# Eight-layer kernel on one core: the third layer's tail, the sign layer and the fifth layer as one order of work over token chunks

### Which function is being tuned?

```python
# layer 2, its end
g = o * sigmoid(gate)
rms = sqrt(mean(gg * gg, per head) + EPS)
return (gg / rms * norm_w) @ wo
# layer 3, the sign layer: w is +1 or -1 by a table of booleans
h = s0 * (concat([x, -x]) @ w0)      # 256 -> 512
h = relu(h) * 2
h = s1 * (h @ w1)                    # 512 -> 512
h = relu(h) * 2
h = s2 * (h @ w2)                    # 512 -> 128
# layer 4: every head has one token, softmax is 1: out = (x @ wv) @ wo.T, with biases
# layer 5, its router
scores = sigmoid(x @ router_w.T)     # 128 -> 64, then groups and top 8
```

### What does the change do?

The state loop of layer 2, layers 3 and 4 and the layernorm and router of layer 5 are written as one hand-ordered list of steps per engine, each step for one chunk. Gate, rms and output steps of the first chunks stand inside the last nine of the 32 loop iterations. Relu is read from PSUM twice: by ScalarE, which writes the high part, and by VectorE, which writes the low part by one instruction, max(x, 0) minus the high part. The scales of the sign layer are folded into signs of the matrices and one factor sigma; the last sign matrix is centred, so that its centring product goes away. The sign matrices are made by ScalarE inside the loop. Router products have the tokens as the stationary side, so that they come out as tokens by experts; the sigmoid is applied on that. The router of layer 7 takes this form too. The rest of the kernel stays the same. The core of the diff ("..." where lines are left out):

```diff
-CENTRED = (1, 2, 4, 6)
...
+CENTRED = (1, 2, 3, 4, 6)
...
+ROOTS += [("rms", 2, 0), ("post", 2, 0), ("rms", 2, 1), ("rms", 2, 2), ("pre", 3, 0), ("post", 2, 1), ("post", 2, 2),
+          ("pre", 3, 1), ("rms", 2, 3), ("pre", 3, 2), ("post", 2, 3), ("pre", 3, 3)]
+SETTLED = len(ROOTS)
+ROOTS += [("post", 3, 0), ("pre", 4, 0), ("post", 3, 1), ("post", 4, 0), ("pre", 4, 1), ("pre", 5, 0), ("post", 3, 2),
+          ("post", 4, 1), ("pre", 4, 2), ("pre", 5, 1), ("post", 3, 3), ("post", 4, 2), ("pre", 4, 3), ("pre", 5, 2),
+          ("post", 4, 3), ("pre", 5, 3)]
...
+CENTRE_BANKS = (1, 2, 1, 3) + (1, 3) * 4
+COMB_BANK = 2
...
+def root_bank(k):
+
+    if k < FRONT_ROOTS:
+        return ROOT_BANKS[k % 2]
+    return 0 if k < SETTLED else (2, 0)[k % 2]
...
-        sign0, sign1, sign2 = parts[:, 6, 0:512], parts[:, 7, 0:2048], parts[:, 6, 512:1024]
-        hid1 = [parts[:, k, 0:T] for k in (2, 3)]
-        hid2 = [parts[:, k, 0:T] for k in (4, 5)]
+        sign0, sign2 = parts[:, 6, 0:512], parts[:, 6, 1024:1536]
+        hid1 = [[parts[:, k, 0:T] for k in pair] for pair in ((2, 3), (0, 1))]
+        hid2 = [parts[:, k, 0:T] for k in (10, 11)]
+        comb_rhs = g[:, 12, 0:1040].rearrange("p (k n) -> p k n", k=8)
+
...
+            def root_of(kind, layer, c):
+
+                k = root(kind, layer, c)
+                pe.wait_ge(s["sq_pool" if kind == "pre" else "sq_act"], square_count(kind, layer, c))
+                if k == FRONT_ROOTS:
+                    pe.wait_ge(s["og_ready"], 1)
+                else:
+                    pe.wait_ge(s["root_read"], k if k < SETTLED else k - 1)
+                if k == SETTLED:
+                    pe.wait_ge(s["comb_ready"], 2)
+                mm(ps[:, root_bank(k), :], W(2, "head_mean") if kind == "rms" else averaging, y[:, cols(c)])\
...
+            def first(c, m):
+
+                pe.wait_ge(s["x_split"], c + 1)
+                if c == 0:
+                    pe.wait_ge(s["signed"], 2)
+                else:
+                    pe.wait_ge(s["a2_split"], 4 * (c - 1) + m + 1)
+                in_parts(ps[:, 4 + m, :], sign0[:, m * 128:m * 128 + 128],
+                         (x_hi[:, cols(c)], x_lo[:, cols(c)])).then_inc(s["a1_bank"], 1)
...
+            def second(c, m):
+
+                for k in range(4):
+                    if m == 0:
+                        pe.wait_ge(s["a1_split"], 4 * c + 4 if k == 0 else 4 * c + k + 1)
+                    last = in_parts(ps[:, 4 + m, :], sign1(k)[:, m * 128:m * 128 + 128],
+                                    tile_of(hid1[c % 2], k), k == 0, k == 3)
+                last.then_inc(s["a2_bank"], 1)
...
+            def third(c):
+
+                bank = centre_free(3, c)
+                pe.wait_ge(s["signed"], 3)
+                for k in range(4):
+                    pe.wait_ge(s["a2_split"], 4 * c + k + 1)
+                    last = in_parts(bank, sign2[:, k * 128:k * 128 + 128], tile_of(hid2, k), k == 0, k == 3)
+                last.then_inc(s["centred"], 1)
...
+            def router(layer, n_experts, c):
+
+                pe.wait_ge(s["w_loaded"], 16 * (layer + 1))
+                h(layer, c)
+                for a in range(c * TILES, (c + 1) * TILES):
+                    last = mm(turned(a, n_experts), normed[:, a * P:(a + 1) * P], W(layer, "router"))
+                last.then_inc(s["sc_bank"], 1)
+
+            def router5(c):
+                pe.wait_ge(s["a2_split"], 4 * (CHUNKS - 1) + 1 + c // 2)
+                router(5, 64, c)
...
+                if k == 26:
+                    wo(0)
+                if k == 31:
+                    wo(1)
...
+            root_of("post", 2, 1)
+            wo(2)
             sum_heads(8 * CHUNKS - 1)
-            variance("rms", 0, W(2, "head_mean"))
-            for c in range(CHUNKS):
-                pe.wait_ge(s["nrm_ready"], c + 1)
-                mm(ps[:, c, :], wo_normed, G(5, c)).then_inc(s["centred"], 1)
-            boundary(2)
-
-
-            pe.wait_ge(s["setup_done"], SETUP["f_setup"])
-            pe.wait_ge(s["x_ready"], x_at(3) + CHUNKS)
-            pe.wait_ge(s["h_ready"], h_at(3) + CHUNKS)
-
-            def in_parts(o, w, x, start=True, stop=True):
-
-                mm(o, w, x[0], start, False)
-                return mm(o, w, x[1], False, stop)
-
-            def first(c):
-                pe.wait_ge(s["fx_split"], c + 1)
-                pe.wait_ge(s["a1_relu"], 4 * c)
-                for m in range(4):
-                    in_parts(ps[:, m, :], sign0[:, m * 128:m * 128 + 128],
...
+            third(3)
+            root_of("post", 3, 3)
+            attend(2)
+            root_of("post", 4, 2)
+            root_of("pre", 4, 3)
+            router5(1)
+            root_of("pre", 5, 2)
+            attend(3)
+            router5(2)
+            root_of("post", 4, 3)
+            root_of("pre", 5, 3)
+            router5(3)
+
 
...
-                for c in range(CHUNKS):
-                    h(layer, c)
-                    mm(ps[0:n_experts, c, :], W(layer, "router"), H(c)).then_inc(s["lg_bank"], 1)
+                if layer == 7:
+                    pe.wait_ge(s["sel_loaded"], 16)
+                    for c in range(CHUNKS):
+                        router(layer, n_experts, c)
                 pe.wait_ge(s["x_ready"], x_at(layer) + CHUNKS)
-                for c in range(CHUNKS):
-                    pe.wait_ge(s["lg_ready"], CHUNKS * order + c + 1)
...
+            def rstd_back(kind, layer, c):
+
+                k = root(kind, layer, c)
+                act.wait_ge(s["root_bank"], k + 1)
+                f(rstd[:, cols(c)], ps[:, root_bank(k), :], ACT.Ln, bias=eps6 if kind == "rms" else eps5)\
+                    .then_inc(s["root_read"], 1)
+                act.wait_ge(s["root_read"], k + 1)
+                f(rstd[:, cols(c)], rstd[:, cols(c)], ACT.Exp, scale=-0.5).then_inc(s["root_ready"], 1)
...
+            def first_hi(c, m):
+
+                act.wait_ge(s["a1_bank"], 4 * c + m + 1)
+                if c == 0:
+                    act.wait_ge(s["qm_used"], 8 * CHUNKS)
+                if c >= 2:
+                    act.wait_ge(s["a2_bank"], 4 * (c - 1))
+                f(tile_of(hid1[c % 2][0], m), ps[:, 4 + m, :], ACT.Relu).then_inc(s["a1_relu"], 1)
...
-            def first(c):
-                act.wait_ge(s["a1_split"], 4 * c)
-                for m in range(4):
-                    act.wait_ge(s["a1_bank"], 4 * c + m + 1)
-                    f(g[:, 0, m * N:(m + 1) * N], ps[:, m, :], ACT.Relu, scale=scales[:, 0:1])\
-                        .then_inc(s["a1_relu"], 1)
...
-                f(g[:, 1, 0:w], ps[:, 4:6, :].rearrange("p b n -> p (b n)")[:, 0:w], ACT.Copy)\
+                f(g[:, 1, 0:w], ps[:, 4:6, :].rearrange("p b n -> p (b n)")[:, 0:w], ACT.Sigmoid)\
...
+            dve.wait_ge(s["bools_loaded"], 16)
+            scale3 = W(3, "s")
+            chain(v.tensor_scalar(sigma_of, scale3, 0.0, None, ALU.is_lt))
+            tt(tmp[:, 0:512], kbool[:, 0:512], kbool[:, 512:1024], ALU.subtract)
+            chain(v.tensor_reduce(less_2, kbool[:, 3072:3584].rearrange("p (k n) -> p k n", k=4), AX_X, ALU.add))
...
+            def lo_of(home, bank, k, done):
+                at = slice(k * N, (k + 1) * N)
+                v.scalar_tensor_tensor(home[1][:, at], bank, 0.0, home[0][:, at].bitcast(F32),
+                                       ALU.max, ALU.subtract).then_inc(s[done], 1)
+
+            def first_lo(c, m):
+                dve.wait_ge(s["a1_relu"], 4 * c + m + 1)
+                lo_of(hid1[c % 2], ps[:, 4 + m, :], m, "a1_split")
+
...
+                if k == 23:
+                    gated_out(0)
+                    gated_out(1)
+                if k == 25:
+                    rms_scaled(0)
+                if k == 26:
+                    gated_out(2)
+                if k == 28:
+                    add_back(2, 0)
+                if k == 30:
+                    rms_scaled(1)
+            h_back(3, 0)
+            rms_scaled(2)
+            add_back(2, 1)
+            gated_out(3)
+            add_back(2, 2)
+            first_lo(0, 0)
+            first_lo(0, 1)
+            h_back(3, 1)
+            first_lo(0, 2)
...
-            def split(o, src):
-
-                chain(v.tensor_copy(o[0], src))
-                chain.wait()
-                return tt(o[1], src, o[0].bitcast(F32), ALU.subtract)
...
-            def split_hidden(o, c, buffer, used, relu, done):
-                dve.wait_ge(s[used[0]], used[1])
-                for k in range(4):
-                    dve.wait_ge(s[relu], 4 * c + k + 1)
-                    at = slice(k * N, (k + 1) * N)
-                    split((o[0][:, at], o[1][:, at]), g[:, buffer, at]).then_inc(s[done], 1)
```

More of the change, by code:

```diff
@@ L140, in h_at, with x_count, h_count, centred_count @@
     return CHUNKS * (layer - 2) if layer else 0
+def x_count(layer, c):
+    return CHUNKS + ADDED.index((layer, c)) + 1
+def h_count(layer, c):
+    if 3 <= layer <= 5:
```

(284 more changed lines are left out.)

284 lines of the change are left out of this document (161 added, 123 removed).

### What did one profiled run look like?

The page is one execution under the profiler, slowest core; times in us unless marked ns, Lnnn a source line. Parts: engine busy times, 40 slices in busy tenths (PEclk is TensorE's granted clock), DMA queues, the critical chain, the costliest instruction groups (busy, mean ns, idle before and its releaser), DMA issues.

```text
span 1179.3 us, 11504 instructions
## 1 busy us (share of the span) xinstructions
PE 964.2 (82%) x3005; PEld 551.7 (47%) x3005; DVE 849.8 (72%) x1146; ACT 654.2 (55%) x1187; POOL 639.2 (54%) x448
## 2 busy tenths in 40 slices
PE   6779885888879863799999999876778877874996
PEld 3334332333346422688888888432223332333784
DVE  5995348999686467466666666588999999644664
ACT  5756766000454662456555555778666666372555
POOL 3030135899410132577777777403999999432672
PEclk9979997899999986899999999987899899997899
DMA  2000300000010000766676767000000000002661
GB/s 76 1 0 1 117 17 1 0 1 0 24 39 1 17 7 9 155 144 155 141 158 138 162 136 159 30 0 1 1 0 1 0 1 0 14 7 52 146 133 36
DMA packets 18645, 61.29 MB, mean 52 GB/s; under 512 B 2560, under 2 KB 12416, under 8 KB 12800
## 3 DMA queue, kind: packets, MB, share of 16 engines
q1 hardware_dynamic: 18608, 60.86, 22.1%
HBM read 59.15 MB, written 1.70 MB: 52 GB/s over the span
## 4 chain that ended last, share of the span: by engine, by line
PE 39%; DVE 18%; POOL 11%; issue 9%; ACT 4%; DMA 2%; POOLq 0%; DVEq 0%; SPq 0%; ACTq 0%
PE ps L408 38%; POOL g L1513 7%; DVE g L1541 2%; DVE g L1843 2%; DVE resid L1541 2%; ACT rstd L963 2%; DVE tmp L1541 2%; DVE y L2094 2%; DVE g L2050 1%; ACT g L963 1%; DMA g<-coef_scratch 1%; DVE parts L1541 1%; POOL tmp L1522 1%; POOL rstd L1522 1%; POOL g L1500 1%
## 5 line engine op out<-in xcount | busy, mean ns | idle before, releaser
L408 PE MATMUL ps<-parts 128*128 128x512 f32 x1704 | 414.2, 404 | 31.8 <-DVE g L1541 12.6
L408 PEld LDWEIGHTS ps<-parts 128*128 128x128 f32 x1704 | 326.2, 193 | 118.9 <-DVE g L1541 13.5
L1464 POOL TENSOR_TENSOR parts<-g,parts 128x512 fp32r<-128x512 f32 x168 | 217.5, 1295 | 157.9 <-ACT parts L963 153.9
L963 ACT ACTIVATE g<-ps 128x512 f32<-128x512 f32 (+2 forms) x298 | 175.9, 595 | 201.9 <-PE ps L408 173.1
L408 PE MATMUL ps<-g,arena 128*128 128x512 f32 (+1 forms) x392 | 191.2, 627 | 38.5 <-POOL g L1500 18.4
L1541 DVE TENSOR_TENSOR ps<-g,ps 128x512 f32<-128x512 f32 x168 | 116.9, 696 | 111.2 <-PE ps L408 89.5
L1513 POOL TENSOR_TENSOR g<-g 128x1024 f32<-128x1024 f32 x64 | 149.1, 2363 | 51.1 <-DVE g L1541 50.7
L963 ACT ACTIVATE parts<-g 128x512 fp32r<-128x512 f32 (+2 forms) x252 | 126.3, 534 | 34.3 <-DVE g L1541 18.4
L1541 DVE TENSOR_TENSOR g<-ps,g 128x512 f32<-128x512 f32 (+1 forms) x164 | 115.5, 704 | 40.1 <-DMA g<-coef_scratch 16.5
L408 PEld LDWEIGHTS ps<-g,arena 128*128 128x128 f32 (+1 forms) x392 | 74.5, 197 | 148.4 <-issue 85.0
L963 ACT ACTIVATE ps<-g,small 128x512 f32<-128x512 f32 x131 | 85.1, 682 | 50.3 <-DVE g L2094 29.4
(11 more groups left out here) (180 smaller groups left out, 1084.5 us busy)
## 6 DMA issues: line engine op xcount, KB each, us to landing
g<-coef_scratch SPq DMA_DIRECT2D x80, 512.0 KB, 6.2
g<-in_moe_dram SPq DMA_DIRECT2D x42, 192.0 KB, 4.8
g<-in_rope_dram SPq DMA_DIRECT2D x1, 2048.0 KB, 8.7
arena<-in_weights_dram SPq DMA_DIRECT2D x1, 1348.5 KB, 5.8
arena<-in_weights_dram SPq DMA_DIRECT2D x1, 1028.5 KB, 4.7
g<-in_x_dram SPq DMA_DIRECT2D x4, 256.0 KB, 4.1
out_dram<-g SPq DMA_DIRECT2D x4, 256.0 KB, 2.5
arena<-in_weights_dram SPq DMA_DIRECT2D x1, 838.0 KB, 7.3
```

Of the source, the lines that this page charges most:

```text
L408: return nc.tensor.matmul(o, lhsT, rhs, start=start, stop=stop, **kw)
L963: return nc.scalar.activation(o, i, func, **kw)
L1464: pv.tensor_tensor(hid_lo[:, cols(c)], g[:, 6, (c % 2) * N:(c % 2 + 1) * N], hid_hi[:, cols(c)].bitcast(F32), ALU.subtract).then_inc(s["hl ...
```

### What were the times without the change?

| what | before |
|---|---|
| time, median of 3 | 1183.58 us |
| profiled execution, its own time | 1181.15 us |
| profiled execution, span of the trace | 1179.3 us |
| TensorE busy, share of the span | 964.2 us, 82% |
| VectorE busy | 849.8 us, 72% |
| ScalarE busy | 654.2 us, 55% |
| GpSimd busy | 639.2 us, 54% |
| granted TensorE clock, mean | 0.932 of full speed |
| last state scan of layer 2 ends | 305.8 us |
| router scores copied for the selection | 430.6 us |

### What happened to the run time?

Run time went down by 1.5%.

The changed kernel takes 1164.11 us (median of 4 runs, 1163.53 to 1164.56) against 1183.2 us before (1180.99 to 1183.78): ratio 0.9848, 95% interval 0.9835 to 0.986. That is 18.0 us by the ratio and 19.1 us by the medians. The profiled execution has a span of 1162.2 us against 1179.3, so the traces differ by 17.1 us.

The account below looks back on a forecast made before the run. Stages were taken as limited in turn, VectorE in the state loop and TensorE only in the sign layer. Scores 18 us earlier and about 1 us from layer 7's router gave 1183.6 - 19 = 1164.6 us; predicted 1165, between 1154 and 1177.

Parts of the forecast that it names:

- layer 7's router: Router of layer 7, near the end of the kernel: it loses its transposes, about 1 us won.
- Only the sign layer fills TensorE: Between last state scan and copied scores, TensorE is full only in the sign layer: busy 51.7 of 54.0 us.
- the loss of VectorE's separate cast: Sign layer's splits: the separate cast goes, the subtraction keeps its 0.69 us on VectorE; no gain was stated.
- The start of the sign layer: End of layer 2's state loop: loop about 6 us longer, hidden tiles start near 321 us instead of 338, 17 won.
- The sign stretch: First hidden tile to last sign product: 321 + 44 sign products + 14 other products + 12 waits = 391 us.
- The lone last chunk: Behind the last sign product: one chunk alone, some 18 steps of about 1.1 us and the sigmoid, 22 us.
- The sum: Scores at 413 us instead of 430.6, 18 us earlier; with layer 7's router, 1183.6 - 19 = 1164.6 us.
- The way to the slower side: Fixed engine lists: if some 28 roots each hold TensorE up another 0.9 us, 25 us are lost, giving 1190 us.

### Why the prediction came out right, and where its steps did not

The prediction said 1165 us (1154 to 1177) and faster with 0.93; 1164.11 us were measured. The total was right, but its split between causes was not.

**What made it faster.** Cheaper operations, for about half of it or more, and the new order for the rest. With all changed operations but the old order by stages the kernel took 0.9916 of before (0.9894 to 0.9937), 9.9 us less, or 12.6 us less from the first state scan to the copied scores; the order brings it down to 0.9848, 8 us by the ratios and 4.7 us by those marks. The prediction gave the operations 1 us (layer 7's router) and the order 18. Layer 7's router brought 2.0 us at its scores and 0.5 us at the end of the trace. Of the operations run alone the largest is the split: with the relu read from PSUM by both engines and VectorE's separate cast gone (and for that the scales folded into the last one and a second home for the first hidden layer), the kernel took 0.993 of before (0.9903 to 0.9957), 8.3 us less, or 6.3 us less between the same marks. The router by tokens alone brought 2.4 us and the centred matrix alone nothing (ratio 1.001): the 1.9 us that it won in the trace went again, to VectorE's additions beside GpSimd (1.1 us) and to a granted clock of 0.50 in three root products (0.9 us). Between last sign product and scores the staged kernel is still 4.4 us shorter than the one with the router alone; it has the centred matrix without a copy out of PSUM, and this combination was not run by itself. In the chunk by chunk order the split was not taken back, so what it is worth there stays open.

**The step that failed: "Only the sign layer fills TensorE".** It was read from 51.7 busy us of 54.0, and with it the loss of VectorE's separate cast was put at nothing. In the trace before, TensorE waits for VectorE at the start of each chunk's second product stage, and pairs of products start 1.06 us apart instead of 0.47. The busy time hides part of this: a pair between two waits is booked with 0.73 us, a pair in a stream takes 0.47. From the first low part of a hidden tile to the last sign product 53.35 us passed, with TensorE busy for 50.4; with the cast gone the same stretch took 48.1 us, all of them busy. The Trainium skill, "TensorE: Matmul & The Clock Gate", section "Step-by-step: what each phase is for", says that the drain of one matmul overlaps the fill of the next and only an isolated one shows it. The trace fits this (0.73 against 0.47 us for a pair), but the ends of matmuls in this profile are modelled, so only the starts are measured.

**The start of the sign layer.** Said: layer 2's state loop grows by 6 us, and the first hidden tile of the sign layer is split near 321 us instead of 338. Measured: the loop grows by 7.3 us and starts 1.7 us later, the last scan ends at 314.7 us and the first low part starts at 325.2: 12.8 us won, not 17. One residual addition inside the loop took 2.36 us instead of 0.69, as GpSimd worked from 302.99 to 305.34 us beside it. The Trainium skill, "SBUF — State Buffer", section "Who interferes with whom", says that a VectorE instruction with two SBUF inputs contends with a GpSimd instruction that reads SBUF, as they share a port pair under an exclusive lock. The trace agrees: the addition ends at 305.88 us, 0.54 us after GpSimd's. That the overlap with the loop is worth its price was right: with the same steps behind the loop the kernel took 0.996 of before instead of 0.9848.

**The sign stretch.** Said: 44 us of sign products, 14 us of root products (a square times the averaging matrix) and layer 4, 12 us of in-order waits, end at 391 us. Measured: 64.0 us, end at 389.1 us. TensorE is busy for 61.3 us of them and idle for 2.7. At 0.233 us each, the 184 sign products in it take 43 us (an estimate from the starts), which leaves 18 us for the other products: 13 root products of 0.84 us (eight sign products and one root product repeat every 2.70 us), products of layer 4, layer 2's last output products and one chunk's router. So the other products were put 4 us too low, and of the 12 us of waits 2.7 came: a product of another chunk stands in nearly each gap. This made good the late start.

**The lone last chunk.** Said: behind the last sign product one chunk goes alone through some 18 steps of about 1.1 us and the sigmoid, 22 us. Measured: 25.8 us to the copied scores, in 26 pieces of the chain and the sigmoid. The chain after, in order of time (start, us, what; "x2" is one root product, "x8" one chunk's router):

```profile
398.24 1.14 PE ps L469 x2
...
407.68 1.97 PE ps L469 x2
409.66 0.02 issue
409.68 0.70 ACT rstd L1124
...
411.90 1.95 PE ps L469 x8
```

The last two products ran at the lower of TensorE's levels: from 404 to 409 us the granted clock was 0.88, from 409 to 415 us 0.50 of 2.4 GHz, that is 1.2 GHz, after TensorE had been idle for 4.1 us. The last root product took 1.97 us instead of 1.14, one chunk's router 1.95 instead of 1.0: 1.8 us of the 3.8 missing. Of the other 2 us, 1.2 are an in-order wait, a term that the prediction put at nothing here: the last chunk is not alone. Its square for layer 4's post norm (ScalarE, first line) is ready at 401.33 us, but its root product (last line) stands in TensorE's list behind the router of the chunk ahead, which waits for VectorE:

```profile
400.66 0.67 ACT L1124 ACTIVATE y<-ps,small 128x512 f32<-128x512 f32 x1
...
401.62 1.08 PE L469 MATMUL ps<-arena,normed 128*128 128x64 f32 x8 [1.40 <-DVE normed L1873]
402.54 1.08 PE L469 MATMUL ps<-y,const 128*128 128x512 f32 x2
```

**The sum.** The first low part came 4.2 us later than said, the sign stretch was 6.0 us shorter, and the stretch behind it 3.8 us longer. So the scores stood at 414.9 us where 413 were said. That three misses cancel to 2 us is luck; the forecast of the total was better than its steps.

**The way to the slower side.** In-order waits at the roots were to cost 25 us. As long as sign products surround them, TensorE is idle for 2.7 us in all. Where they do not, the fear was sound: with layer 4 held back behind the sign layer, the stretch from the last sign product to the scores took 40.8 us instead of 25.8, more than by stages (32.1), and the kernel took 0.9959 of before. An estimate from the single products puts 8.5 of the 15.0 us between the two to the lower clock. The order by stages also has four PSUM banks each for roots and centred values, where this one has two; what the banks are worth was not measured.

### What carries over to other kernels?

An engine busy for 95% of a stretch is not full: look at the start times of its instructions. If some stand apart by just the time that another engine needs for one tile, that engine sets the pace, and one instruction less on it for each tile pays (here 8.3 us by the ratio, 6.3 us between marks of the traces, for 32 casts of 0.42 us). A chunk by chunk order pays only where each chain of dependent steps has independent work beside it: with both overlaps it beat the stages (0.9848 against 0.9916), with either one removed it took longer than they did (0.996 and 0.9959, whose intervals begin at 0.9935 and 0.994, where that of the stages ends at 0.9937; from the first scan to the scores 217.7 and 217.5 us against 211.4). Put such a chain beside a full engine even at the full price of its own work; 7.3 us of work in the loop took away 17 us of waiting behind it.

### What did the runs show of the hardware?

The clock works against lone chains: with layer 4 held back the granted clock between the sign layer and the scores was 0.70, and a root product took 2.0 us instead of 1.12; in stage order, with four chunks at a time, it stayed at 0.95. Fewer products can bring this too: with the four centring products gone and the order unchanged, TensorE had one root product of 1.12 us in 4.0 us, no idle time of it longer than 2.0 us, and then the granted clock was 0.50 and a root product took 2.08 us; with them it stayed at 1.00. Beside GpSimd's reads of SBUF, a VectorE addition of two SBUF operands took 1.03, 1.41 or 2.36 us instead of 0.69, while the subtraction with one operand in PSUM kept its 0.685 us in the mean of 32; 14 of these ran with a GpSimd instruction beside them, at 0.68 to 0.69 us.
